# Metaformer kernel, stage A: the second norm folded into the W product, the first norm three tiles ahead

**Trace summary.** How to read it: one execution, slowest core, us unless ns; L and a number is a source line. 1 busy time by engine, 2 the same in 40 slices (tenths; PEclk the granted TensorE clock), 3 DMA queues, 4 the chain that set the end, 5 groups by cost and what they waited for, 6 DMA issues and landing times. The chain is left out here.

```text
span 5632.0 us, 81128 instructions
## 1 busy us (share of the span) xinstructions
PE 4611.7 (82%) x18767; PEld 2731.3 (48%) x18767; DVE 3890.6 (69%) x12815; ACT 2492.4 (44%) x5675; POOL 2211.3 (39%) x3490
## 2 busy tenths in 40 slices
PE   7999999999999999999979847776777777765577
PEld 3444444444444444444433326666666666662233
DVE  6777777777777777777767646766776676672444
ACT  3444444444444444444437635555555555550000
POOL 2333232322322232223220018777777877871000
PEclk9999999999999999999999868888888888887666
DMA  1221212121221212121229985565565555549899
GB/s 47 76 74 64 78 61 77 61 75 64 75 76 63 78 60 78 60 79 60 78 86 375 399 325 190 182 198 171 168 201 179 167 186 198 165 150 341 327 414 384
DMA packets 434568, 871.35 MB, mean 155 GB/s; under 512 B 27760, under 2 KB 161328, under 8 KB 417776
## 3 DMA queue, kind: packets, MB, share of 16 engines
q1 hardware_dynamic: 429552, 857.75, 43.4%
q0 software_dynamic: 4608, 9.45, 0.6%
HBM read 429.83 MB, written 437.26 MB: 154 GB/s over the span
## 5 line engine op out<-in xcount | busy, mean ns | idle before, releaser
L526 PE MATMUL psum<-basis,herm 128*128 128x512 f32 x4608 | 2146.7, 593 | 0.0
L526 PEld LDWEIGHTS psum<-basis,herm 128*128 128x128 f32 x4608 | 817.1, 191 | 736.1 <-issue 620.9
L692 DVE SCALAR_TENSOR_TENSOR basis<-z,basis 128x512 f32<-128x512 f32 x1792 | 1142.7, 685 | 0.0
L566 ACT ACTIVATE t_tm<-psum,shift,rstd 128x128 f32<-128x128 f32 x1024 | 384.8, 456 | 1210.3 <-DVE shift L678 1210.3
L665 DVE BATCH_NORM_STATS2 sub_stats<-psum 128x6 f32<-128x128 f32 x2048 | 454.4, 284 | 420.3 <-PE psum L512 420.3
L1046 ACT ACTIVATE tokens<-psum,shift_t,root_t 128x128 f32<-128x128 f32 x1024 | 385.4, 459 | 699.0 <-POOL shift_t L1111 570.2
L1018 PE MATMUL psum<-band,blur_in 128*128 128x320 f32 (+4 forms) x2944 | 657.2, 377 | 1.7 <-ACT blur_in L1046 1.7
L622 POOL TENSOR_TENSOR var_eps<-moments,eps_t 128x4 f32<-128x4 f32 x256 | 51.1, 200 | 1516.0 <-DVE moments L670 1516.0
L1018 PEld LDWEIGHTS psum<-band,blur_in 128*128 128x128 f32 x2944 | 538.7, 208 | 111.9 <-issue 17.1
L625 POOL TENSOR_TENSOR rstd<-var_eps,minus_half 128x4 f32<-128x4 f32 x512 | 573.8, 1121 | 45.0 <-POOL var_eps L622 9.5
L978 PE MATMUL psum<-ident,x_ring 128*128 128x128 f32 x2048 | 337.0, 304 | 230.1 <-ACT tokens L1046 101.9
(11 more groups left out here) (135 smaller groups left out, 6183.7 us busy)
## 6 DMA issues: line engine op xcount, KB each, us to landing
chunk<-wx_dram SPq DMA_DIRECT2D x40, 2048.0 KB, 19.7
x_in<-in_x_dram SPq DMA_DIRECT2D x256, 256.0 KB, 3.0
x_dram<-x SPq DMA_DIRECT2D x256, 256.0 KB, 2.1
wx_dram<-wx SPq DMA_DIRECT2D x32, 2048.0 KB, 6.6
y_dram<-chunk SPq DMA_DIRECT2D x32, 2048.0 KB, 18.7
x_ring<-x_dram SPq DMA_DIRECT2D x256, 256.0 KB, 3.0
y_ring<-y_dram SPq DMA_DIRECT2D x32, 2048.0 KB, 11.9
x_dram<-x_ring SPq DMA_DIRECT2D x256, 256.0 KB, 2.0
```

Of the source, the lines that this page charges most:

```text
L526: mm = pe.matmul(p_conv[c % 2][:], herm[:, k, :], basis[:, c % 2, k, :], start=(k == 0), stop=(k == DEG))
L566: ins = act.activation(dst[:, at], src[:, at], func, bias=bias[:, j:j + 1], scale=scale[:, j:j + 1])
L692: dve.scalar_tensor_tensor(basis[:, k, d, :], z2[:, k, :], float(CENTRE[d]), basis[:, k, d - 2, :], ALU.subtract, ALU.mult).then_inc(basis ...
```

**Timings so far.**

| what | value |
|---|---|
| median of 3 runs | 5629.66 us (5628.26 to 5634.2) |
| profiled execution: own time, span | 5633.86 us, 5632.0 us |
| PE busy, whole span | 4611.7 us (82%) |
| DVE busy, whole span | 3890.6 us (69%) |
| ACT busy, whole span | 2492.4 us (44%) |
| POOL busy, whole span | 2211.3 us (39%) |

**Computes.**

```python
# x: (32, 128, 64, 64)
x = x + _L0_conv_ref(_ln_c(x), L0_conv_weights)
t = _to_tokens(x)
t = t + _L0_ffn_ref(_ln_t(t), L0_ffn_W, L0_ffn_V, L0_ffn_gamma, L0_ffn_beta)
x = _from_tokens(t, x)
...
# in _L0_conv_ref, degree 8
xf = jnp.tanh(xf) * (np.sqrt(2 * degree + 1) + EPS)
hermite = _hermite_basis(xf, degree)
y = jnp.einsum('bid,iod->bo', hermite, weights)
...
# in _L0_ffn_ref
Wx = jnp.einsum('bti,hi->bth', x, W)
flat = Wx.reshape(B * T, H)
mean = jnp.mean(flat, axis=0)
var = jnp.var(flat, axis=0)
...
def _ln_t(v, eps=1e-5):
    m = jnp.mean(v, axis=-1, keepdims=True)
    s = jnp.var(v, axis=-1, keepdims=True)
    return (v - m) / jnp.sqrt(s + eps)
```

**Patch.** The second norm is no longer applied to the tokens. W is multiplied by the centring matrix once (`w_c`), x1 goes into that product directly, and the result is multiplied by the inverse root of each token when DVE, no longer ACT, evicts it from PSUM. For that the inverse roots, which POOL has with tokens on partitions, are stored to memory as a row of 512 and loaded back to all 128 partitions (`rstd_rows`). To make the row contiguous, x1 is turned with every fourth token. Gone are t_tm, t_cm, shift2 and their transposes, and the instructions of ACT for them. The mean and variance of the first norm are taken three tiles ahead instead of two, x is held in eight tiles instead of four, z has two PSUM banks instead of one, and the pieces of DVE's step stand in another order.

```diff
+        w_c = sb("w_c", [P, P], scope=scope_a)
...
-        x_in = sb("x_in", [P, 4, TOK], scope=scope_a)
+        X_RING = 8
+        ROWS_RING = 4
+        x_in = sb("x_in", [P, X_RING, TOK], scope=scope_a)
...
-        rstd2 = sb("rstd2", [P, 2, SUB], scope=scope_a)
-        shift2 = sb("shift2", [P, 2, SUB], scope=scope_a)
-        t_tm = sb("t_tm", [P, 2, TOK], scope=scope_a)
-        t_cm = sb("t_cm", [P, 2, TOK], scope=scope_a)
+        rstd2 = sb("rstd2", [P, ROWS_RING, SUB], scope=scope_a)
+        rstd_rows = sb("rstd_rows", [P, ROWS_RING, TOK], scope=scope_a)
...
-        p_x, p_z, p_conv, p_x1, p_t, p_wx = (banks[0], banks[7]), banks[1], banks[2:4], banks[4], banks[5], banks[6]
+        p_x, p_z, p_conv, p_x1, p_wx = (banks[0], banks[7]), (banks[1], banks[5]), banks[2:4], banks[4], banks[6]
...
-                if has(3) and c >= 1:
-                    sp.dma_start(x_in[:, (c + 3) % 4, :], x_tile(r, c + 3)).then_inc(x_loaded[(c + 3) % 4], 16)
-                n = c - 2
-                if has(-2) and n % IMG_TILES == IMG_TILES - 1:
+                if has(5) and c >= -1:
+                    wait(sp, x_turned, r, c + 1)
+                    sp.sem_inc(passed, 1)
+                    sp.dma_start(x_in[:, (c + 5) % X_RING, :], x_tile(r, c + 5)).then_inc(x_loaded[(c + 5) % 4], 16)
+                if has(-2):
+                    n = c - 2
+                    k = n % ROWS_RING
+                    wait(sp, rstd2_ready, r, n)
+                    sp.sem_inc(passed, 1)
+                    sp.dma_start(rstd_dram[k, :].rearrange("(p s) -> p s", p=P), rstd2[:, k, :]).then_inc(rstd2_stored, 16)
+                    wait(sp, rstd2_stored, r, n, per=16)
+                    sp.sem_inc(passed, 1)
+                    wait(sp, wx_ready, r, n - 3)
+                    sp.sem_inc(passed, 1)
+                    sp.dma_start(rstd_rows[:, k, :], rstd_dram[k, :].partition_broadcast(P)).then_inc(rows_loaded[n % 2], 16)
...
             pe.transpose(banks[7][:, 0:P], v_raw[:], ident[:]).then_inc(turned, 1)
             pe.transpose(banks[7][:, P:2 * P], w_raw[:], ident[:]).then_inc(turned, 1)
+            pe.wait_ge(turned_used, 2)
+            pe.matmul(banks[7][:, 2 * P:3 * P], centre[:], w_t[:], start=True, stop=True).then_inc(turned, 1)
             pe.wait_ge(herm_ready, 1)
-            pe.wait_ge(turned_used, 2)
+            pe.wait_ge(turned_used, 3)
...
                 if has(1):
                     wait(pe, z_ready, r, c + 1)
-                    wait(pe, basis_ready, r, c, per=DEG, sub=1)
-                    turn(p_z, z_tm[:, (c + 1) % 2, :], z_turned)
-                if has(-2):
-                    wait(pe, t_tm_ready, r, c - 2)
-                    wait(pe, t_ready, r, c - 3)
-                    turn(p_t, t_tm[:, c % 2, :], t_turned)
+                    wait(pe, basis_ready, r, c - 1, per=DEG, sub=1)
+                    wait(pe, z2_ready, r, c - 1)
+                    turn(p_z[(c + 1) % 2], z_tm[:, (c + 1) % 2, :], z_turned)
                 mix(0, 1)
                 if has(-1):
                     wait(pe, x1_ready, r, c - 1)
-                    wait(pe, t_tm_ready, r, c - 2)
-                    turn(p_x1, x1[:, (c - 1) % 4, :], x1_turned)
+                    wait(pe, sub2_done, r, c - 2)
+                    by_place = x1[:, (c - 1) % 4, :].rearrange("p (q j) -> p j q", j=SUB)
+                    for j in range(SUB):
+                        mm = pe.transpose(p_x1[:, j * P:(j + 1) * P], by_place[:, j, :], ident[:])
+                    mm.then_inc(x1_turned, 1)
                 mix(1, 3)
-                if has(2):
-                    wait_slot(pe, x_loaded, r, c + 2)
-                    wait(pe, z_ready, r, c)
-                    turn(p_x[c % 2], x_in[:, (c + 2) % 4, :], x_turned)
+                if has(3):
+                    n = c + 3
+                    if not isinstance(r, int) or n >= 0:
+                        pe.wait_ge(x_loaded[n % 4], 64 * r + 16 * (n // 4 + 1))
+                    wait(pe, z_ready, r, c + 1)
+                    turn(p_x[n % 2], x_in[:, n % X_RING, :], x_turned)
                 mix(3, 5)
-                if has(-2):
-                    wait(pe, t_ready, r, c - 2)
-                    wait(pe, wx_ready, r, c - 3)
-                    pe.matmul(p_wx[:], w_t[:], t_cm[:, c % 2, :], start=True, stop=True).then_inc(wx_done, 1)
+                if has(-3):
+                    wait(pe, x1_ready, r, c - 3)
+                    wait(pe, wx_ready, r, c - 4)
+                    pe.matmul(p_wx[:], w_c[:], x1[:, (c - 3) % 4, :], start=True, stop=True).then_inc(wx_done, 1)
                 mix(5, DEG + 1)
-            pipeline(pe, step, 16, 8, 2, 2)
...
-                    act.activation(z2[:, k, :], p_z[:], ACT.Square).then_inc(z2_ready, 1)
+                    act.activation(z2[:, k, :], p_z[k], ACT.Square).then_inc(z2_ready, 1)
                     wait(act, z2_ready, r, c + 1)
                     act.activation(basis[:, k, 0, :], z2[:, k, :], ACT.Exp, scale=-0.5 * Z_SCALE ** 2)\
                        .then_inc(gauss_ready, 1)
-                if has(-2):
-                    k = c % 2
-                    wait(act, t_turned, r, c - 2)
-                    wait(act, wx_done, r, c - 4)
-                    act.activation(t_cm[:, k, :], p_t[:], ACT.Copy).then_inc(t_ready, 1)
-                if has(-1):
-                    k = (c - 1) % 2
-                    wait(act, shift2_ready, r, c - 1)
-                    wait(act, t_turned, r, c - 3)
-                    normalise(t_tm[:, k, :], ACT.Identity, p_x1, rstd2[:, k, :], shift2[:, k, :], t_tm_ready)
                 if has(2):
                     k = c % 2
                     wait(act, shift_ready, r, c + 2)
                     wait(act, z_turned, r, c)
                     normalise(z_tm[:, k, :], ACT.Tanh, p_x[k], rstd[:, k, :], shift[:, k, :], z_ready)
...
-                if has(-2):
...
-                    wait(act, wx_done, r, n)
-                    rows = slice(part * TILE_ROWS, (part + 1) * TILE_ROWS)
-                    act.activation(wx[:, b % 2, :].rearrange("p (s r) -> p s r", r=IMG_H)[:, :, rows],
-                                   p_wx.rearrange("p (r s) -> p s r", s=IMG_W), ACT.Copy).then_inc(wx_ready, 1)
-            pipeline(act, step, 16, 24, 2, 2)
+            pipeline(act, step, 16, 8, 2, 2)
...
-            def inverse_root(r, c, given, eps, values, added_eps, added, result, ready, free):
+            def inverse_root(r, c, given, eps, values, added_eps, added, result, ready):
                 k = c % 2
                 wait(pool, given, r, c)
                 pool.tensor_tensor(added_eps[:, k, :], values[:, k, :, 1], eps[:], ALU.add).then_inc(added, 1)
                 wait(pool, added, r, c)
-                wait(pool, free, r, c - 2)
-                pool.tensor_tensor(result[:, k, :], added_eps[:, k, :], minus_half[:], ALU.pow).then_inc(ready, 1)
+                pool.tensor_tensor(result, added_eps[:, k, :], minus_half[:], ALU.pow).then_inc(ready, 1)
             def step(r, c, has):
                 if has(-1):
-                    inverse_root(r, c - 1, moments2_ready, eps_t, moments2, var2_eps, eps2_added, rstd2, rstd2_ready,
-                                 t_tm_ready)
-                if has(2):
-                    inverse_root(r, c + 2, moments_ready, eps_c, moments, var_eps, eps_added, rstd, rstd_ready, z_ready)
-            pipeline(pool, step, 16, 8, 2, 2)
+                    n = c - 1
+                    if not isinstance(r, int) or n >= ROWS_RING:
+                        alone(pool, rstd2_stored, 256 * r + 16 * (n - ROWS_RING + 1))
+                    inverse_root(r, n, moments2_ready, eps_t, moments2, var2_eps, eps2_added, rstd2[:, n % ROWS_RING, :],
+                                 rstd2_ready)
+                if has(3):
+                    n = c + 3
+                    if not isinstance(r, int) or n >= 2:
+                        alone(pool, z_ready, 16 * r + n - 1)
+                    inverse_root(r, n, moments_ready, eps_c, moments, var_eps, eps_added, rstd[:, n % 2, :], rstd_ready)
+            pipeline(pool, step, 16, 8, 3, 3)
             pool.wait_ge(bn_step, 2)
             pool.tensor_tensor(bn_tmp[:, 1:2], bn_tmp[:, 0:1], minus_half[:, 0:1], ALU.pow).then_inc(bn_root, 1)
...
             dve.wait_ge(turned_used, 1)
             dve.tensor_copy(w_t[:], banks[7][:, P:2 * P]).then_inc(turned_used, 1)
+            dve.wait_ge(turned, 3)
+            dve.tensor_copy(w_c[:], banks[7][:, 2 * P:3 * P]).then_inc(turned_used, 1)
             dve.memset(bn_tmp[:], 1e-5).then_inc(herm_ready, 1)
-            def token_moments(r, c, given, src, parts, parts_done, values, ready):
+            def token_moments(r, c, given, src, parts, parts_done, values, ready, free=None):
                 k = c % 2
+                if free is not None and (not isinstance(r, int) or c >= 2):
+                    alone(dve, free, 16 * r + c - 1)
                 wait(dve, given, r, c)
```

(84 more changed lines are left out.)

**Estimate beforehand.** DVE's work and waits were taken to set the old 11.27 us tile, PE the new one at 10.0 + 0.25 us; (11.27 - 10.25) x 256 = 261 us less, about 5370 us. It predicted 5375 us, range 5300 to 5480.

**After the run.** Faster: a run takes 4.2% less time than it did.

The changed kernel takes 5389.43 us (median of 4 runs, 5382.57 to 5399.58) against 5628.96 us for the kernel before on the same chips: a ratio of 0.9575, 95% interval 0.9555 to 0.9596. The profiled execution took 5399.58 us, its span 5397.7 us.

A forecast was written before the change was run, and what follows sets the result against it.

The forecast's parts named there:

- DVE's waits set the pace before: Stage A, kernel before: DVE's 8.68 us of work plus 2.4 us of waits in its chain make the 11.27 us tile.
- PE needs 10.54 us a tile and 10.0 us without the transposes of t_tm: Stage A, PE: busy 10.54 us a tile; dropping four transposes, at most 0.60 us, taken as 0.5, leaves about 10.0.
- PE then limits, with 0.25 us for hand-offs: Stage A after the change: PE's 10.0 us plus an estimated 0.25 us for late hand-offs from DVE and ScalarE.
- DVE comes to 9.2 us of work and 0.5 us of waits: Stage A, DVE: loses a 0.147 us shift, gains a 0.674 us multiplication, keeps 0.5 of 2.4 us waits: 9.7 us.
- ScalarE's loss of work limits nothing, the row's way through memory costs nothing: Stage A: ScalarE's lost work limits nothing; the row has about a tile's time before it is needed, so nothing charged.
- The other side, 5765 us: Stage A rival: DVE keeps all waits, moved to gaussian and memory row, and pays 0.53 us more a tile; slower 0.09.

**Why the prediction was right, and where its sum was not.**

The prediction gave 5375 us, and the kernel took 5389.43 us. **The main cause** of the gain is that the mean, variance and root of the first norm are taken a tile earlier, with the shift and tanh early in their engines' steps, so that PE no longer starts each tile late and DVE's round trips no longer make up the period. Put alone on the kernel before, the new order gave 5381.65 us, 0.9571 of the kernel before on its chip against 0.9575 for the whole change; without its moved statistics it still gave 5397.35 us (0.9566). The folded norm, which is most of the code, was not needed for the gain. The two kernels have the same time by two different limits: with the order alone PE is full, at 10.34 us a tile; with the folded norm PE needs only 9.94 us, but a loop through PE and DVE takes 20.48 us for two tiles and holds a tile at 10.33 us in the mean. With x1 turned 0.86 us later in PE's step the loop let go, and the saving of the folded norm came out: 5300.61 us (0.939).

- *DVE's waits set the pace before.* Right in the main. DVE waited 327.3 us for the turned x1, 103.9 us for the root and 63.4 us for its own statistics, over 204 tiles. After the change the first two were gone, PE's wait for z (142.6 us before) as well, and a tile fell from 11.27 to 10.33 us. The prediction had put two basis functions in front of the statistics of the turned x1 to hide that wait. The wait falls in two ways: with the statistics directly behind the x1 addition again it was 0.84 us a tile, not the 1.60 us of before, because PE's wait for z was gone in that run too and it reaches the turn of x1 sooner; the two basis functions in front hide the rest. The second half is worth some 80 us with the folded norm (5470.5 us without it) and nothing measurable without that norm.
- *PE needs 10.54 us a tile and 10.0 us without the transposes of t_tm.* This is the term that was mis-sized. The 10.54 us were busy time of a PE that was being held up. With the order alone PE passed a tile in 10.34 us with those transposes, busy 2194 of 2200 us; with the change its steps without a wait are 9.94 us long. So the folded norm is worth 0.40 us to PE, near the 0.5 us forecast, but the new order alone already reached 10.34 us, where the sum needed both parts for its 10.25 us. For the order alone the same way of reckoning had given 10.8 us and 5510 us.
- *PE then limits, with 0.25 us for hand-offs.* The sum came out (10.33 us against 10.25 us), but the 0.25 us was an estimate that nothing measured stood behind, and that it came so close is luck. What fills it is not hand-offs here and there but a loop over two tiles: the turn of z on PE, 1.94 us to DVE's first basis function, 9.73 us of DVE up to the end of the next x1 addition, 0.06 us to the turn of that x1 and 8.75 us of PE's work up to the turn of z that starts the next round, 20.48 us or 10.24 us a tile. PE's steps of 9.94 us without a wait and 10.54 us with one take turns. Three runs bear the loop out. With four more transposes a tile on PE, only 0.2 us of their 0.43 us came through (5436.94 us): half, as they count once in two tiles. With the multiplication's operands contiguous, 0.35 us shorter, again half came through (5339.18 us). With x1 turned 0.86 us later the loop falls to 9.81 us a tile, PE's own 9.94 us take over, and a tile measured 9.95 us.
- *DVE comes to 9.2 us of work and 0.5 us of waits.* Measured: 9.43 us of work and 0.90 us of idle time. The multiplication was priced at the x1 addition's 0.674 us and took 1.03 us; with contiguous operands it took 0.68 us. The folded norm thus took 0.40 us from PE and put 0.75 us more work on DVE in sum, inside the loop; PE's saving did not show until x1 was turned later.
- *ScalarE's loss of work limits nothing, the row's way through memory costs nothing.* Both agree with what was measured: the order alone kept ScalarE's work (1082 us busy of 2200) at the same time, and no wait of DVE for the row is listed between 400 and 2600 us of the change's trace. A run without the row was not made. In the order alone, tanh was moved ahead of the second norm's work on ScalarE; in the change it comes early because that work is gone, so the folded norm does one piece of the new order there.
- *The other side, 5765 us.* It needed DVE to keep all its waits. All its idle time fell from 2.59 us to 0.90 us a tile, and the new wait for the gaussian, which that rival foresaw, is 0.49 us of it.

Open: which piece of the early first norm does most (three tiles ahead, the shift's place, tanh's place, the longer ring of x) was not taken apart. The folded norm was not run with the old order, so it is not shown how much of the gain it would have brought by itself. The second z bank was not taken away from the changed kernel; it is only known that the order reached its time with one bank. Stage A alone got 255 us shorter in the two profiles, while their spans differ by 234 us (5397.7 against 5632.0 us); why the later stages took some 21 us longer is not known.

**What to carry to other kernels.**

Where an engine that works in order is idle within a full step, first ask which round trips stand in its chain, and try the new order alone before rewriting the arithmetic: here a few moved pieces and a longer ring gave all that the rewrite gave, and the rewrite's own saving came out only when a loop it had run into was opened. Read an engine's floor from start to start of its steps where it waits for nothing, not from its busy time while it is held up. After such a change look for pairs of waits, A for B and B for A: each small, they were one loop here, and moving one piece off it gave some 90 us more. See over how many tiles such a loop closes: PE's steps of 9.94 and 10.54 us in turns showed that this one takes two, and so a cost or a saving inside it moved the time by half.

**What the runs showed of the hardware that was not expected.**

The multiplication on DVE with rows and columns swapped reads the product in PSUM and the row in SBUF with steps of 64 elements (256 bytes) and writes runs of 8 elements to wx; it took 1030 ns, and with contiguous operands 680 ns. ScalarE made the same swap before, with PSUM as its only source, in 607 ns, against 578 ns for its contiguous copy of a PSUM bank; so the steps in PSUM and the short runs of writing cost ScalarE little. Which operand costs DVE the 350 ns was not taken apart. The turn of x1 by every fourth token, a stride of 16 bytes, made PE's weight load 206 ns instead of 141 ns in the mean. The transposes took 283 ns in the median, against 273 ns for those of x1 before; their mean of 295 ns holds some of up to 388 ns. The weight loads of x1 and, beside them, of the input tile without a stride:

```profile
L558 PEld LDWEIGHTS psum<-ident,x 128*128 128x128 f32 x852 | 120.6, 206 | 200.7 <-DVE x L709 200.6
L527 PEld LDWEIGHTS psum<-ident,x_in 128*128 128x128 f32 x852 | 106.9, 141 | 112.8 <-issue 112.8
```

The Trainium skill says on its page "SBUF — State Buffer", in the section "Door 1: The DMA port swizzle (why `[64,N]` ≈ `[32,N]`)", that SBUF has lines of 16 bytes and that an access that crosses to a new line pays. The weight load's 206 against 141 ns agrees with it, and so does DVE's 1030 against 680 ns, if the row's steps in SBUF are what costs.
